# Attention groups from one chunk pair, first loads split, and a new order of work in a two-layer conditioned transformer

### What does this kernel compute?

```python
# layer 0
ada = silu(cond) @ ada_w.T + ada_b
g1, g2, s1, s2, sh1, sh2 = split(ada, 6)
h = ln(x) * (1.0 + s1) + sh1
q, k, v = split(h @ qkv_w.T + qkv_b)           # 16 heads x 16, rope on q and k
x = x + (softmax(q k / 4) v @ proj_w.T + proj_b) * g1
h2 = ln(x) * (1.0 + s2) + sh2
x = x + (gelu(h2 @ fc1_w.T + fc1_b) @ fc2_w.T + fc2_b) * g2
# layer 1
shift1, scale1, shift2, scale2 = split(swiglu(cond @ w_t1 + b_t1) @ w_t2 + b_t2, 4)
x = x + mha(rmsnorm(x, g1) * (1.0 + scale1) + shift1)
x = x + swiglu(rmsnorm(x, g2) * (1.0 + scale2) + shift2)   # 256 -> 2048 -> 1024 -> 256
```

### What does the change do?

The groups of heads are formed anew: a group's four heads all come from one chunk pair, so that a fill waits for one pair's store. The weights' rows, the scratch's shape and the fill's addresses follow. The prologue issues six loads only, each with its own semaphore count, the condition's weights in three parts; the others are issued by the main program at ticks of their own. The silu of the condition, its widening and the bias for layer 1's gate move from the prologue into the main program. The conditioning of layer 0 is computed in two halves (`mod_0`), the second one, the gates and layer 1's network behind the first projections. The network's last weights lie where layer 1's weights are put later. The fixed opening order is gone: all pieces have ticks, four times finer (112 a group), and the whole list of ticks is another one, the tail's too. The diff, cut to its core (left out: the tick tables, the waits on the new counts, and the prologue's bodies that moved):

```diff
-SQ = 28
+SQ = 112
...
 def first_pieces():
 
-    def gates(b):
-        return [("pe", "gates", b), ("dve", "gates", b)]
-
-    pieces = [("dve", "norm_stats", 0, 0), ("dve", "norm_var", 0, 0), ("pool", "root", 0, 0),
-              ("dve", "norm_rows", 0, 0), ("pe", "mod_0"), ("dve", "mod_0")]
-    pieces += gates(0) + [("pe", "norm_turn", 0, 0)] + gates(1)
+    pieces = [("act", "silu"), ("dve", "half_gate"), ("dve", "silu"), ("pe", "mod_0", 0), ("dve", "norm_stats", 0, 0),
+              ("dve", "norm_var", 0, 0), ("pool", "root", 0, 0), ("dve", "mod_0", 0), ("dve", "norm_rows", 0, 0),
+              ("pe", "norm_turn", 0, 0)]
     pieces += [("act", "modulated", 0, 0, k) for k in range(KC)]
     for pair in range(2):
         for c in (2 * pair, 2 * pair + 1):
             pieces += [("pe", "qk", 0, c), ("act", "take", 0, c)]
-        pieces += rope_pieces(0, pair)
-    pieces += [("sp", "fill", 0), ("sp", "fill", 1)]
-    for t in range(T):
-        pieces += [("pe", "v", 0, t), ("dve", "take_v", 0, t)]
-    pieces += gates(2) + [("pe", "net_1")]
-    return pieces
-
-
-def first_steps():
-
-    beside = {0: [("dve", "net_1"), ("act", "net_gate"), ("pe", "gates", 3)],
-              1: [("dve", "net_gate")], 3: [("dve", "gates", 3)],
-              3 + NET_PARTS: [("dve", "net_2")]}
-    steps = [("sp", "load_x", 2)]
-    for i in range(T * QUAD):
-        steps.append((None, "peaks", 0, i))
-        steps += beside.get(i, [])
-        if 2 < i < 3 + NET_PARTS:
-            steps.append(("pe", "net_2", i - 3))
-    return steps + [("sp", "load_x", 3)] + top_pieces(0)
+        pieces += rope_pieces(0, pair) + [("sp", "fill", pair)]
+        if pair == 0:
+            for t in range(T):
+                pieces += [("pe", "v", 0, t), ("dve", "take_v", 0, t)]
+    pieces += [("pe", "mod_0", 1), ("dve", "mod_0", 1)]
+    for b in range(B):
+        pieces += [("dve", "widen", b), ("pe", "gates", b), ("dve", "gates", b)]
+    pieces += [("pe", "net_1"), ("dve", "net_1"), ("act", "net_gate"), ("dve", "net_gate")]
+    return pieces + [("pe", "net_2", part) for part in range(NET_PARTS)] + [("dve", "net_2")]
+
+
+FIRST_AT = (-1462,
...
-    if n:
-        for m in range(T * QUAD // 2):
-            pieces += [(at["peaks"][m], None, "peaks", n, 2 * m + e) for e in range(2)]
-        pieces += [(tick, *piece) for tick, piece in zip(at["top"], top_pieces(n))]
+    for m in range(T * QUAD // 2):
+        pieces += [(at["peaks"][m], None, "peaks", n, 2 * m + e) for e in range(2)]
+    pieces += [(tick, *piece) for tick, piece in zip(at["top"], top_pieces(n))]
...
+LOAD_AT = {'row': -863,
+ 'trig': -1349,
+ 'ada1': -1261,
+ 'ada2': -1244,
+ 'grow': -860,
+ 't1': -965,
+ 't2': -850,
+ 'x1': -715,
+ 'wf0': -987,
+ 'wf1': -463,
+ 'x2': -154,
+ 'x3': -509}
...
-    return first_pieces() + first_steps() + [p[1:] for p in sorted(ticked(), key=lambda p: p[0])]
+    return [p[1:] for p in sorted(ticked(), key=lambda p: p[0])]
...
-                def load_x(j):
-
-                    sp.wait_ge(*filled("net_1" if j == 2 else "net_2"))
-                    sp.dma_start(xs[:, j], x_v[j]).then_inc(x_in[j], 16)
+                def load(name):
+
+                    if name in ("x1", "x2", "x3"):
+                        j = int(name[1])
+                        if j == 2:
+                            sp.wait_ge(*filled("net_1"))
+                        if j == 3:
+                            sp.wait_ge(*filled("gates", B - 1))
+                        sp.dma_start(xs[:, j], x_v[j]).then_inc(x_in[j], 16)
+                    elif name == "wf1":
+
+                        sp.wait_ge(*filled("net_2"))
+                        sp.dma_start(wf[:, NWF // 2:NWF], w_f32[:, NWF // 2:NWF]).then_inc(s_wf[2], 16)
...
-                        sp.dma_start(scratch[u % 2, pair, :, s].rearrange("g d f t -> g d (f t)"),
+                        sp.dma_start(scratch[u % 2, pair, :, :, :, s].rearrange("g a e d f t -> (g a e) d (f t)"),
...
-                    if g == 0:
-                        for pair in range(2):
-                            sp.wait_ge(*spill_landed(u, pair))
+                    sp.wait_ge(*spill_landed(u, g // 2))
...
-                                         scratch[u % 2, :, 8 * op + 2 * g + e, op:op + 3].rearrange(
+                                         scratch[u % 2, g // 2, 2 * op + g % 2, :, e, op:op + 3].rearrange(
...
+                    pe.wait_ge(wide_in, b + 1)
+                    if b == 0:
+                        pe.wait_ge(s_ada[2], 16)
                     for k in range(KC):
-                        last = nc.tensor.matmul(bank[:, :], wide[b][:, k, :], ada[:, k, 0:2 * C],
+                        last = nc.tensor.matmul(bank[:, :], wide[b][:, k, :], ada_g[:, k, :],
...
-                def mod_0():
-
-                    bank, full, free, before = place("mod_0")
-                    pe.wait_ge(s_ada, 16)
-                    for n in range(4 * KC):
+                def mod_0(m):
+
+                    bank, full, free, before = place("mod_0", m)
+                    if before:
+                        pe.wait_ge(free, before)
+                    if m == 0:
+                        pe.wait_ge(silu_in, 2)
+                    pe.wait_ge(s_ada[m], 16)
+                    for n in range(2 * KC):
                         for k in range(KC):
-                            c = 2 * C + n * P
+                            c = 2 * C * m + n * P
...
+    t2 = wf[:, NWF // 2:NWF].rearrange("p (k n) -> p k n", k=KC)
...
-            for dst, src in ((cond, cond_t.rearrange("p (k b) -> p k b", k=KC)), (col[:, :], cols),
-                             (eye[:, :], ident), (trig[:, :, :].rearrange("p w t -> p (w t)"), rope),
-                             (grow, gate_row.partition_broadcast(P))):
-                sp.dma_start(dst, src).then_inc(s_small, 16)
-            sp.dma_start(ada, w_ada.rearrange("p (k n) -> p k n", k=KC)).then_inc(s_ada, 16)
+            sp.dma_start(cond, cond_t.rearrange("p (k b) -> p k b", k=KC)).then_inc(s_small[0], 16)
             sp.dma_start(xs[:, 0], x_v[0]).then_inc(x_in[0], 16)
-            sp.dma_start(wf[:, 0:NWF // 2], w_f32[:, 0:NWF // 2]).then_inc(s_wf[0], 16)
-            sp.dma_start(row[:, :], rows.partition_broadcast(P)).then_inc(s_row, 16)
-            sp.dma_start(t1, w_t1.rearrange("p (k n) -> p k n", k=KC)).then_inc(s_t, 16)
-            for k in range(KC):
-                sp.dma_start(t2[k], w_t2[:, k * 4 * C:(k + 1) * 4 * C]).then_inc(s_t, 16)
-            sp.dma_start(xs[:, 1], x_v[1]).then_inc(x_in[1], 16)
-            for c in range(NSTAGE):
-                sp.dma_start(stage[c], w_split[:, c * CHUNK:(c + 1) * CHUNK]).then_inc(w_in[c], 16)
-            sp.dma_start(wf[:, NWF // 2:NWF], w_f32[:, NWF // 2:NWF]).then_inc(s_wf[1], 16)
+            sp.dma_start(ada[:, :, 0:2 * C], ada_v[:, :, 0:2 * C]).then_inc(s_ada[0], 16)
+            sp.dma_start(col[:, :], cols).then_inc(s_small[1], 16)
+            sp.dma_start(eye[:, :], ident).then_inc(s_small[2], 16)
+            sp.dma_start(wf[:, 0:PROJ[0]], w_f32[:, 0:PROJ[0]]).then_inc(s_wf[0], 16)
...
-                for g in range(NQ):
-                    for e in range(2):
-                        h = g * QUAD + pair * 2 + e
-                        order.append(op * C + h * HD + halves[layer][half * HALF:(half + 1) * HALF])
+                for h in range(2 * QUAD * pair, 2 * QUAD * (pair + 1)):
+                    order.append(op * C + h * HD + halves[layer][half * HALF:(half + 1) * HALF])
...
```

More of the change, by code:

```diff
@@ L119, in first_pieces @@
             pieces += [("pe", "qk", 0, c), ("act", "take", 0, c)]
-        pieces += rope_pieces(0, pair)
-    pieces += [("sp", "fill", 0), ("sp", "fill", 1)]
-    for t in range(T):
-        pieces += [("pe", "v", 0, t), ("dve", "take_v", 0, t)]
-    pieces += gates(2) + [("pe", "net_1")]
-    return pieces
-def first_steps():
-    beside = {0: [("dve", "net_1"), ("act", "net_gate"), ("pe", "gates", 3)],
-              1: [("dve", "net_gate")], 3: [("dve", "gates", 3)],
-              3 + NET_PARTS: [("dve", "net_2")]}
-    steps = [("sp", "load_x", 2)]
-    for i in range(T * QUAD):
-        steps.append((None, "peaks", 0, i))
-        steps += beside.get(i, [])
-        if 2 < i < 3 + NET_PARTS:
-            steps.append(("pe", "net_2", i - 3))
-    return steps + [("sp", "load_x", 3)] + top_pieces(0)
+        pieces += rope_pieces(0, pair) + [("sp", "fill", pair)]
[8 more added lines that the diff above has]
+FIRST_AT = (-1462,
+ -798,
+ -1447,
+ -1309,
+ -1227,
+ -1155,
+ -1302,
+ -1156,
+ -1101,
+ -1172,
+ -1416,
+ -1230,
+ -1145,
+ -829,
+ -1042,
+ -808,
+ -1053,
+ -1090,
+ -865,
+ -801,
+ -780,
+ -746,
+ -656,
+ -910,
+ -835,
+ -892,
+ -816,
+ -815,
+ -666,
+ -608,
+ -601,
+ -887,
+ -669,
+ -725,
+ -488,
+ -644,
+ -611,
+ -595,
+ -487,
+ -604,
+ -601,
+ -608,
+ -763,
+ -668,
+ -833,
+ -543,
+ -600,
+ -670,
+ -525,
+ -527,
+ -600,
+ -523,
+ -464,
+ -589,
+ -471,
+ -413,
+ -816,
+ -696,
+ -702,
+ -652,
+ -668,
```

(253 more changed lines are left out.)

280 lines of the change are left out of this document (66 added, 214 removed).

### What did one profiled run look like?

One profiled execution on the slowest core, in us unless ns is written; L12 is line 12 of the kernel. 1 busy time (PEld: TensorE's weight loads), 2 busy tenths in 40 slices (PEclk: granted clock), 3 DMA queues, 4 the chain that ended last, 5 costly groups with the idle time before them and its releaser, 6 DMA issues.

```text
span 883.2 us, 14213 instructions
## 1 busy us (share of the span) xinstructions
PE 804.7 (91%) x4800; PEld 493.7 (56%) x4800; DVE 636.5 (72%) x1348; ACT 491.3 (56%) x1015; POOL 290.4 (33%) x263
## 2 busy tenths in 40 slices
PE   2908999899999999999999999999999999999497
PEld 2504333254665466556654666466856775677396
DVE  3225864679897889887988788888868788864344
ACT  0200555556874687558665777766547655666132
POOL 0310131034345433443345333631244222222234
PEclk9955786799999999999999999999999999999799
DMA  8372244414411441144114413453104502100000
GB/s 318 118 215 55 70 134 130 99 48 132 134 37 37 132 132 37 40 129 132 38 37 131 133 38 85 128 148 73 37 26 132 148 21 60 37 2 1 24 2 25
DMA packets 33480, 76.26 MB, mean 86 GB/s; under 512 B 4480, under 2 KB 9216, under 8 KB 33024
## 3 DMA queue, kind: packets, MB, share of 16 engines
q1 hardware_dynamic: 33408, 75.35, 30.4%
HBM read 39.42 MB, written 35.65 MB: 85 GB/s over the span
## 4 chain that ended last, share of the span: by engine, by line
PE 71%; DVE 11%; issue 6%; POOL 4%; DMA 3%; ACT 2%; SPq 1%; POOLq 0%; DVEq 0%; ACTq 0%
PE ring L888 16%; PE ps_o L819 12%; PE ps_b L905 11%; PE ring L805 8%; PE ring L792 8%; DVE top L1066 6%; PE ring L757 4%; PE ring L858 3%; POOL sines L1381 2%; PE ring L770 2%; PE ring L830 1%; DMA scratch<-low 1%; DMA kt<-scratch 1%; PE ring L739 1%; PE ring L916 1%
## 5 line engine op out<-in xcount | busy, mean ns | idle before, releaser
L1066 DVE TENSOR_REDUCE top<-ring 128x1 f32<-128x512 f32 x512 | 322.4, 682 | 71.1 <-PE ring L805 69.7
L1290 ACT ACTIVATE pr<-ring 128x512 f32<-128x512 f32 x512 | 268.5, 608 | 71.7 <-PE ring L792 62.0
L1422 POOL TENSOR_TENSOR act_l<-mlp,act_h 128x256 fp32r<-128x256 f32 x128 | 100.7, 787 | 270.3 <-DVE act_h L1143 270.3
L805 PE MATMUL ring<-kt,qt 48*128 48x512 f32 x512 | 136.9, 482 | 26.4 <-DMA kt<-scratch 23.4
L819 PE MATMUL ps_o<-pr,va 128*17 128x512 f32 x1024 | 143.1, 645 | 0.2
L792 PE MATMUL ring<-qt,kt 49*128 49x512 f32 x512 | 126.4, 470 | 6.8 <-DMA qt<-top_t 2.5
L805 PEld LDWEIGHTS ring<-kt,qt 48*128 48x128 f32 x512 | 59.4, 195 | 105.5 <-issue 68.0
L1324 ACT ACTIVATE mlp<-ring,col 128x256 f32<-128x256 f32 x128 | 61.2, 478 | 99.7 <-PE ring L888 73.5
L792 PEld LDWEIGHTS ring<-qt,kt 49*128 49x128 f32 x512 | 55.3, 192 | 74.9 <-issue 48.3
L888 PE MATMUL ring<-hh,wl 128*128 128x256 f32 x384 | 83.5, 299 | 5.9 <-issue 3.5
L905 PE MATMUL ps_b<-wh,act_l 128*128 128x256 f32 x256 | 79.8, 312 | 1.2 <-POOL act_l L1422 0.8
(11 more groups left out here) (91 smaller groups left out, 1038.2 us busy)
## 6 DMA issues: line engine op xcount, KB each, us to landing
scratch<-high SPq DMA_DIRECT2D x48, 512.0 KB, 5.0
qt<-scratch SPq DMA_DIRECT2D x64, 192.0 KB, 3.5
kt<-scratch SPq DMA_DIRECT2D x64, 192.0 KB, 4.4
scratch<-low SPq DMA_DIRECT2D x16, 512.0 KB, 5.9
mlp<-in_w_split SPq DMA_DIRECT2D x20, 256.0 KB, 3.2
xs<-in_x SPq DMA_DIRECT2D x4, 512.0 KB, 8.4
wf<-in_w_f SPq DMA_DIRECT2D x2, 1024.0 KB, 11.7
out_x<-xs SPq DMA_DIRECT2D x4, 512.0 KB, 2.9
```

The source lines that it names most:

```text
L805: nc.tensor.matmul(bank[:, :], qt[r:r + SHIFT, n % NSLOT, h // 2, t * P:(t + 1) * P], kt[r:r + SHIFT, n % NSLOT, h // 2, :], start=True, s ...
L1066: nc.vector.tensor_reduce(top[:, n % 2, c:c + 1], bank[:, :], AX_X, ALU.max, negate=True).then_inc(free, 1)
L1290: nc.scalar.activation(pr[:, at % NP, :], bank[:, :], ACT.Exp, scale=SCALE).then_inc(free, 1)
L1422: nc.gpsimd.tensor_tensor(act_l[:, at % 2, :], src, act_h[:, at % 2, :].bitcast(F32), ALU.subtract).then_inc(act_l_in, 1)
```

### How fast was the old version?

| what | value |
|---|---|
| median of 3 runs | 883.62 us |
| the profiled execution: its own time / its span | 884.96 us / 883.2 us |
| busy: TensorE, VectorE | 804.7 us (91%), 636.5 us (72%) |
| busy: ScalarE, GpSimd | 491.3 us (56%), 290.4 us (33%) |
| mean granted TensorE clock | 0.935 |
| moved by DMA | 76.26 MB, mean 86 GB/s |

### Did it help?

The kernel now needs 8.0% less time.

The kernel after the change takes 812.07 us (median of 4 runs, 810.75 to 818.03), the kernel before on the same chip 884.15 us: ratio 0.9197, 95% interval 0.915 to 0.9243. That is 72 us less, where 26 us were forecast. The profiled execution after took 818.03 us and is the longest of its four; its span is 816.1 us beside 883.2 us before, so the traces show 67 of the 72 us.

The account below looks back on a forecast made before the run. The prediction took TensorE, busy 98.11 of 100 us, to bound the body, and the serial chain before group 0's first peaks to be what could shrink: 883.6 - 25.7, about 858 us, 8 times in 10 between 845 and 870.

Parts of the forecast that it names:

- the groups shorten the chain to the first fill: Before group 0's first peaks: the fill follows pair 0's store at 48.7 us, not pair 1's at 58.6; 9.9 us off.
- the prologue's loads: Kernel start: first loads and prologue issues shrink to half or less, first conditioning matmul from 16.16 to about 9 us; 7 us.
- should cost little: Wait for the first fill: the displaced gates, conditioning and values fit into it, at little cost; no size given.
- The chain to the first peaks: Serial chain ending at group 0's first peaks, 64.75 us: fill, conditioning, gates and loads together 25.7 us shorter.
- half of the conditioning: Chain before group 0's first peaks: half of the conditioning leaves it, 3.5 us.
- gates: Chain before group 0's first peaks: the gates' matmuls, 3.62 + 1.72 = 5.3 us, leave it.
- I allow 0 net: Whole body: finer ticks redo its order, with 1.9 us idle per 100 us to gain and more to lose; 0 net.
- a similar slow stretch, only earlier: TensorE's granted clock of 0.70 between 132 and 160 us: a similar slow stretch was expected to remain, only earlier.

### Why was the prediction wrong?

The main cause of the gain is the new order of the work behind the opening. With the new groups of heads alone the kernel took 874.8 us; with the new order added and the old opening kept, 836.6 us. That one step is 38.2 of the 72 us, 21.3 us of it (in the traces) in the stretch from group 4's output copy to group 31's and 16.8 us ahead of it. In the opening up to an estimated 12 of the 16.8 us are less time at half clock; in the body under 2 of the 21.3 us are, and the rest there is denser work at the same idle time. The groups gave 10.1 us. The new opening (split loads, moved conditioning and gates) gave the remaining 24.5 us, the difference of two medians taken beside two medians of the kernel before (884.9 and 884.2 us). Its loads alone are worth 8.6 us by the run that put them back; the moved conditioning and gates were not tried by themselves.

**Right: the groups shorten the chain to the first fill.** 9.9 us were forecast, from pair 0's store landing 9.9 us ahead of pair 1's. Put into the kernel before alone, they gave 10.1 us; with the kernel after's first fills waiting for both pairs again, it took 828.5 us, 16.5 more. That 10.1 lies so close to 9.9 is partly luck: in that trace the peaks came 9.3 us earlier, the opening was 12.9 us shorter and the body 3.3 us longer.

**Right: the prologue's loads.** The wait before the first matmul was to fall from 16.2 to about 9 us; it fell to 7.0. With all first loads issued in the prologue again, the kernel after took 820.7 us, 8.6 us more.

**Off in place: the displaced work "should cost little".** The chain to the first peaks was to be 25.7 us shorter (first fill, half of the conditioning, gates, loads); it was 14.2 us shorter, since gates and network now run right ahead of them (the gates 7.6 us, up to 49.8 us). The work itself was no loss, it had to be done somewhere: TensorE's idle time up to group 4's output copy fell from 51.1 to 17.7 us. Groups and opening together gave 34.6 us in the run times, 9 more than forecast; by themselves they would have left the kernel at an estimated 850 us, inside the range.

**Wrong: "I allow 0 net" for the new order of the body.** This is the step that failed. The forecast gave nothing for the new order, since TensorE was busy 98.1 of 100 us and only 1.9 us were idle. But the share told nothing of how densely TensorE worked. Between groups 4 and 31 the idle time stayed at 8 us (7.6 with the groups alone, 8.1 with the new order as well), while the busy time of the same matmuls fell from 609.9 to 588.0 us. Busy time held peaks spaced out by waits for a bank (eight in 3.34 us where an estimated 1.4 would do, most of them held by ScalarE's exponentials) and the price of changing between score matmuls and others (0.11 us at the first full-height matmul behind a change; 458 changes with the groups alone, 416 with the new order as well). These two make an estimated 9 of the 21.3 us; where the rest lay is open. The Trainium skill, page "Perfetto Trace Analysis", section "Identifying the Most-Contended Engine", warns that matmul busy share does not tell how near TensorE is to its limit; this trace agrees, with 98.8% and 98.6% busy in stretches of 617.4 and 596.1 us for the same work. How far the order can move it was seen when the new ticks were rounded to the old grid: 896.4 us, 84 us more.

**Wrong: "a similar slow stretch, only earlier".** A stretch at a granted 0.70 in the opening was to stay. The mean clock up to group 4's output copy rose from 0.78 over 204.1 us to 0.89 over 154.8 us, and the busy time there fell by 15.9 us for the same matmuls; in the kernel after, from 74 us up to that copy, the clock is full. The time at half clock in the opening was 88.7 us before, 68.3 with the groups alone, 44.4 with the new order as well and 34.1 after the whole change, so the largest step is the order's. That the shorter wait ahead of the first peaks has a part is neither shown nor excluded: when TensorE was kept busy through that wait in the kernel before, the 27 us at half clock behind it came back unchanged, with the same 22.14 us of busy time, but further on half clock fell from 37.5 to 23.9 us, within what runs of one kernel differ by.

The range, 845 to 870 us, left out both terms. That an order can be better without any idle time to win back was in the reader's hands: 597 matmuls stood in a full 100 us, and their durations could have been compared with the shortest of their kind.

### What carries over to other kernels?

A busy share near 100% is no bound on what a new order can give: compare the spacing of equal matmuls with their shortest spacing, look up in the rows of the weight loads what they wait for, and count the changes between tile shapes, before calling a stretch full. Judge a re-ordered kernel by cutting both traces at the same events of the work and setting idle and busy time apart; that tells removed waits from denser work. And do not round or reuse a tuned order on another grid without measuring: here it cost more than the whole change had won.

### What did the runs show of the hardware?

- In the kernel before with the wait filled, the clock fell to half 5 us after 39 us of unbroken matmuls at a granted 1.00, and stayed there for 27 us in which TensorE was busy 22.14 us, at first with peaks alternating with small matmuls. Before it fell TensorE had been busy 4.18 of 5 us with peaks, gates and the first of the small matmuls.
- At the start the granted clock reads 1.00, but the matmuls run at half rate: in the kernel after, the conditioning's sixteen take 3.59 us at 7.03 us (0.22 us each), sixteen more at a granted 0.50 take 3.21 us at 31.94 us (0.20 us each), and eight of the same size take 0.79 us at 49.79 us (0.10 us each). That trace has no record of the clock before 23.1 us. For the first microseconds durations are the better witness.
- Issuing a load can itself take long: in the kernel after with all first loads in the prologue again, the last three of them held SyncE's queue for 5.7 us, where most others took 0.4 to 0.7 us each, and the whole prologue ended behind them.
